# Layer 1 of a two-layer model as one causal stream: attention steps with projections between them

## The chip, the cores and the metric

The kernel runs on the 8 cores of one Trainium2 chip. Each core takes one sequence of the batch (2048 tokens of 1024 features) through the whole model, and no core talks to another. A time is the device time of the slowest core in microseconds (us). A core has TensorE (PE) for matmuls, VectorE (DVE), ScalarE (ACT) and GpSimd (POOL) for the rest, SyncE (SP), which here only issues DMAs, and 16 DMA engines.

## The reference

Two layers, each a mixer and an FFN with a residual and a layer norm behind each. Layer 0 is a linear attention with an MLP of 4096 and then a blockwise 4-bit quantized gated FFN of 2816. Layer 1 is what the change touches:

```python
# attention, 16 heads of 64, causal
qkv = x @ attn_W + attn_b
scores = einsum('bhki,bhqi->bhkq', k, q) / sqrt(64)     # masked where key > query
prob = softmax(scores, axis=keys)
x = layernorm(x + (combined @ out_W + out_b))
# token-mixing FFN
xr = mu_r * x + (1 - mu_r) * x_prev                     # x_prev: the token before
xk = mu_k * x + (1 - mu_k) * x_prev
out = sigmoid(xr @ W_r.T) * (square(relu(xk @ W_k.T)) @ W_v.T)
x = layernorm(x + out)
```

## The kernel before

Every engine has a program written out by hand, and all of them meet by semaphores: a helper records each event under a name ("mm attn v n" is the matmul that ends the values of attention step n), and `wait_ge` waits for such an event. An engine's work is done strictly in the order written, so the order of a program decides what stands behind what. Most of SBUF is one buffer, BIG, whose regions (G1 to G4, GV, WAB) change hands from stage to stage. PSUM is four tensors PSW[0..3] of two banks each; PS[i] and DB[j] are halves of them. x1, x2 and x3 are the activations after the first, second and third layer norm; "turned" is the DMA transpose that brings a tile of 128 tokens (16 tiles, tt; four blocks of 512 tokens, qc) into the layout with features on the partitions.

Layer 0 runs in stages and ends with the quantized FFN. PE works tile by tile (gate and up chains, L283 by the helper `chain`, then the down chain of the tile before), VectorE quantizes the hidden tile, SP transposes it. When the last gate chains are done, SP transposes x2 into G4 and GpSimd loads layer 1's weights with a cast from f32 to f16 (`l0_weight`, L1129).

Layer 1 then runs stage after stage, with a drain of the engines and a wait for all of them in between (`ends`, `begin`):

1. "qkv": 64 chains of 8 matmuls for Q and K (all of x), evicted by VectorE with the bias (L1008, L1012) over four banks; then 16 tiles of V, two banks each, evicted by copies (L1018).
2. "attn": 320 steps, ordered by pair of heads t, then query block qc, then key tile kt. A step is two score matmuls (L478, two heads side by side on 64 rows each), an exp by ScalarE (L658), on the diagonal a mask multiply by GpSimd (L1212), two value matmuls (L495) and two that sum the probabilities (L498). PE issues the scores of step n+2, then the values of step n. Four buffers hold probabilities. A unit is one (t, qc) with 4(qc+1) steps; units alternate between PSW[2] and PSW[3], and VectorE ends each with a reciprocal straight from PSUM (L1029) and a multiply (L1031).
3. "oproj": 16 tiles of 20 matmuls (8 x 2 of out_W, 2 that add x2 through the identity, 2 for the bias), statistics on VectorE (L751, L753), square root on ScalarE (L556), reciprocal and scale on VectorE (L772, L774), normalization on ScalarE (L667), transpose by SP (L1228) into G2. The mixed inputs of block 0 (L1049, L1052) are made between tiles. GpSimd meanwhile loads W_k, W_r and W_v with casts (L1097, 24 DMAs).
4. "mix", for each block qc: PE runs 8 chains for k and 4 double chains for r (128 matmuls), then 4 double chains for the output tiles (64 matmuls). ScalarE evicts with relu (L680) and sigmoid (L686). VectorE squares k (L1066), then makes the 16 mixed inputs of block qc+1, then does the four tiles' gating (L1080), residual (L1083), statistics and normalization (L760). The output is stored tile by tile.

The order on VectorE in the last stage, which the change rewrites:

```python
for qc in range(QC):
    ... 8 squares
    if qc + 1 < QC:
        mixes(qc + 1, 0, 16)
    for j in range(4):
        ... wait mm "mix o" tt; gating, residual, statistics, finish(tt - 1)
```

Of the kernel before, what the change touches and what calls it, by code (L numbers as in the profile page):

```python
# [6 lines left out]
F32 = mybir.dt.float32  # L7
# [18 lines left out]
BF = np.float16  # L26

# [41 lines left out]
def build_core_program(table, final):  # L69
# [29 lines left out]
    dscr("x2scr", [T, D])  # L99

    with contextlib.ExitStack() as ctx:
# [37 lines left out]
        OMU = sb("OMU", [128, 2 * FT], F32)  # L139
        BCT = [sb("bct0", [128, D], F16), sb("bct1", [128, D], F16)]  # L140
# [15 lines left out]
        l0_ld = {v: sig(f"{v}_loaded", 16) for v in ("Wq", "Wk", "Wv", "Wfq", "Wfk", "W1a", "W1b", "awqk", "awv")}  # L156
# [17 lines left out]
        y_st = [sig(f"y_stored{i}", 16) for i in range(4)]  # L174
# [35 lines left out]

        QKW = BIG[:, 49152:65536]
# [3 lines left out]
        YST = [WAB[:, i * 2048:i * 2048 + 2048].bitcast(F32) for i in range(4)]  # L215

        ident = cs["identb"]

        ORDER = ("ffn", "qkv", "attn", "oproj")
        BEFORE = {s: ORDER[i - 1] for i, s in enumerate(ORDER) if i}  # L220

        def begin(e, stage):

            if stage in BEFORE:
                for s in (pe_end, ac_end, dv_end):
                    e.wait_ge(s.at(BEFORE[stage]))

# [45 lines left out]
        def pe_program(h):  # L273
# [15 lines left out]

            def ends(stage):  # L290
                h.drain().then_inc(*pe_end.inc(stage))


# [154 lines left out]
            e.wait_ge(l0_ld["awqk"].at("all"))  # L448
            for i in range(64):
                qk, qc, t = i // 32, i // 8 % 4, i % 8  # L450
                if i < 4:
                    e.wait_ge(ac.at("ffn", "silu", 95))
                    e.wait_ge(dv.at("ffn", "h", 95))
                else:
                    e.wait_ge(dv.at("qkv", "qk", i - 4))
                e.wait_ge(x2_tr[qc].at("all"))
                chain([PS[i % 4][:, :]],
                      [blk(QKW, 8 * qk + ft, 1024, t * 128, t * 128 + 128) for ft in range(FT)],
                      [[blk(G4, ft, T, qc * CW, qc * CW + CW)] for ft in range(FT)]
                      ).then_inc(*mm.inc("qkv", "qk", i))  # L460
            e.wait_ge(l0_ld["awv"].at("all"))
            e.wait_ge(row_l0["abv"].at("all"))
            for tt in range(TT):
                b = (tt % 2) * 2
                e.wait_ge(dv.at("qkv", "qk", 63) if tt < 2 else dv.at("qkv", "v", tt - 2))
                chain([PS[b][:, :], PS[b + 1][:, :]],
                      [blk(G4, ft, T, tt * 128, tt * 128 + 128) for ft in range(FT)],
                      [[blk(WAB, ft, 1024, 0, 512), blk(WAB, ft, 1024, 512, 1024)] for ft in range(FT)],
                      (ones[0:1, 0:128], [BR[0:1, 0:512], BR[0:1, 512:1024]])).then_inc(*mm.inc("qkv", "v", tt))
            ends("qkv")  # L470
            begin(e, "attn")

            def scores(n):
                t, qc, kt, q0 = STEPS[n]
                if n >= 2:
                    e.wait_ge(ac.at("attn", "p", n - 2))
                for hd in range(2):
                    last = h.matmul(PSW[n % 2][:, hd * 512 + q0:hd * 512 + 512],  # L478
                                    blk(G2, t, T, kt * 128, kt * 128 + 128, hd * 64, hd * 64 + 64),
                                    blk(G1, t, T, qc * CW + q0, qc * CW + CW, hd * 64, hd * 64 + 64),  # L480
                                    start=True, stop=True)
                last.then_inc(*mm.inc("attn", "s", n))

            def values(n):
                t, qc, kt, q0 = STEPS[n]
                u = t * QC + qc
                if kt >= 4 * qc:
                    e.wait_ge(pl.at("attn", "mask", n))
                else:
                    e.wait_ge(ac.at("attn", "p", n))  # L490
                if kt == 0 and u >= 2:
                    e.wait_ge(dv.at("attn", "out", u - 2))
                o = PSW[2 + u % 2]
                for hd in range(2):
                    h.matmul(o[hd * 64:hd * 64 + 64, q0:512], vtile(kt)[:, t * 128 + hd * 64:t * 128 + hd * 64 + 64],  # L495
                             prob(n)[:, hd, q0:512], start=(kt == 0), stop=(kt == 4 * qc + 3))
                for hd in range(2):
                    last = h.matmul(o[hd * 64:hd * 64 + 64, 512 + q0:1024], G3[:, 0:64], prob(n)[:, hd, q0:512],  # L498
                                    start=(kt == 0), stop=(kt == 4 * qc + 3))
                last.then_inc(*mm.inc("attn", "v", n))  # L500
            scores(0)
# [5 lines left out]
            ends("attn")  # L507
            begin(e, "oproj")
            e.wait_ge(w_ld.at("oproj"))
            e.wait_ge(row_l0["outb"].at("all"))  # L510
            for tt in range(TT):
                pair = PSW[tt % 4]
                if tt >= 4:
                    e.wait_ge(ac.at("oproj", "ln", tt - 4))
                e.wait_ge(x2_ld[tt % 8].at("oproj", tt))
                chain([pair[:, 0:512], pair[:, 512:1024]],
                      [blk(G4, ft, T, tt * 128, tt * 128 + 128) for ft in range(FT)] + [ident[:, :]],
                      [[blk(WAB, ft, 1024, 0, 512), blk(WAB, ft, 1024, 512, 1024)] for ft in range(FT)]
                      + [[X2[tt % 8][:, 0:512], X2[tt % 8][:, 512:1024]]],
                      (ones[0:1, 0:128], [BR[0:1, 1056:1568], BR[0:1, 1568:2080]])).then_inc(*mm.inc("oproj", tt))  # L520

            e.wait_ge(w_ld.at("mix"))
            for qc in range(QC):
                e.wait_ge(dv.at("mix", "mixed", qc))
                for i in range(8):
                    n = qc * 8 + i
                    e.wait_ge(ac.at("mix", "k", n - 2) if n >= 2 else ac.at("oproj", "ln", 12))
                    chain([PS[i % 2]], [blk(G3, 8 + ft, 1024, i * 128, i * 128 + 128) for ft in range(FT)],
                          [[mixed(qc, 8 + ft)] for ft in range(FT)]).then_inc(*mm.inc("mix", "k", n))
                    if i % 2:  # L530
                        j = i // 2
                        tt = qc * 4 + j
                        e.wait_ge(ac.at("mix", "r", tt - 1) if tt else ac.at("oproj", "ln", 13))
# [886 lines left out]
```

## Time and profile before

| what | value |
|---|---|
| median of 3 runs | 2379.37 us (2377.65 to 2544.79) |
| profiled execution's own time | 2376.55 us |
| its span, slowest core (core 1) | 2375.0 us (cores: 2346.9 to 2375.0) |
| PE busy | 2029.0 us, 85% of the span, 10108 matmuls |
| VectorE busy | 1559.0 us, 66% |
| ScalarE busy | 707.5 us, 30% |
| GpSimd busy | 397.8 us, 17% |

The span is from the first to the last instruction of a core; the execution's own time is 1.55 us more. A busy share is an average over stages with different limits, so what an edit of one stage is worth has to be read from that stage. PE's busy time counts matmuls that run side by side once.

### The profile page before, as it was taken

How to read it: one execution, taken by the hardware profiler on the slowest of the kernel's cores; microseconds unless marked ns; L12 is line 12 of the kernel's file. 1: busy time of each engine (PE TensorE's matmuls, PEld its weight loads, DVE VectorE, ACT ScalarE, POOL GpSimd, SP SyncE). 2: the span in 40 equal slices, each digit the busy share in tenths (PEclk: the TensorE clock that was granted, in tenths of full speed). 3: DMA queues.
4: the chain of work that ended last, by engine and by line, in shares of the span. 5: the costliest groups of instructions: out<-in, count | busy, mean ns of one | idle time of the engine just before them, and what ended most of it. 6: DMA issues, size and time to landing. Idle time of an engine off the chain costs nothing.

```text
span 2375.0 us, 29621 instructions; the slowest of 8 cores (2346.9 to 2375.0 us)
## 1 busy us (share of the span) xinstructions
PE 2029.0 (85%) x10108; PEld 857.0 (36%) x10108; DVE 1559.0 (66%) x2317; ACT 707.5 (30%) x971; POOL 397.8 (17%) x529
## 2 busy tenths in 40 slices
PE   5897797697798989479999999969989889898787
PEld 1332344343343434133444444424432222233333
DVE  3788788376988888557788888834334444346665
ACT  1542323460302122011111222200019888623222
POOL 5221233023232323200000000010012332300000
PEclk9998898899898999787889999979999999999889
DMA  9984448558263545974111111192020000091001
GB/s 154 167 152 77 98 100 176 107 117 232 73 191 111 158 130 145 198 134 98 37 38 34 41 43 43 39 173 62 1 35 2 1 1 1 14 169 32 36 36 71
DMA packets 279795, 209.32 MB, mean 88 GB/s; under 512 B 224224, under 2 KB 228576, under 8 KB 278112
## 3 DMA queue, kind: packets, MB, share of 16 engines
q1 hardware_dynamic: 241632, 104.63, 21.1%
q0 software_dynamic: 38016, 102.80, 20.1%
q8 instruction: 84, 1.38, 0.2%
q14 instruction: 63, 0.52, 0.1%
HBM read 174.36 MB, written 38.27 MB: 90 GB/s over the span
## 4 chain that ended last, share of the span: by engine, by line
PE 38%; DVE 30%; ACT 8%; issue 8%; DMA 6%; SPq 6%; POOL 3%; DVEq 1%; POOLq 0%; ACTq 0%
PE ps L283 33%; ACT BIG L658 7%; DVE BST L751 4%; SPq L1253 3%; DVE QG L719 2%; DVE QSC L740 2%; SPq L1228 2%; DVE BIG L1052 2%; PE ps L495 1%; DVE QSC L942 1%; DVE QG L934 1%; DMA XST<-w_up 1%; DVE QSC L729 1%; DVE QSC L732 1%; DVE XST L734 1%
## 5 line engine op out<-in xcount | busy, mean ns | idle before, releaser
L283 PE MATMUL ps<-BIG 128*128 128x512 f16 x5568 | 1271.3, 390 | 211.5 <-DVE BIG L969 41.5
L283 PEld LDWEIGHTS ps<-BIG 128*128 128x128 f16 x5568 | 547.9, 100 | 913.1 <-issue 368.9
L404 PE MATMUL ps<-BIG 128*128 128x512 f16 x1024 | 232.5, 389 | 48.8 <-DMA BIG<-w2scr 44.3
L658 ACT ACTIVATE BIG<-ps 128x1024 f16<-128x1024 f32 (+1 forms) x320 | 259.5, 937 | 37.5 <-PE ps L478 37.4
L1029 DVE RECIPROCAL XST<-ps 128x512 f32<-128x512 f32 x32 | 107.5, 3358 | 171.2 <-PE ps L498 170.5
L1119 POOL TENSOR_TENSOR bct<-QSC,QG 128x1024 f16<-128x1024 f16 (+1 forms) x57 | 112.1, 1967 | 477.3 <-DVE QSC L740 462.7
L625 ACT ACTIVATE BIG<-ps,consts_f_s 128x512 f16<-128x512 f32 x128 | 87.4, 686 | 340.2 <-PE ps L283 339.7
L283 PE MATMUL ps<-BIG,KVN 128*128 128x512 f16 (+1 forms) x768 | 169.2, 384 | 20.0 <-DVE bct L991 19.1
L404 PEld LDWEIGHTS ps<-BIG 128*128 128x128 f16 x1024 | 100.7, 100 | 178.8 <-issue 67.8
L495 PE MATMUL ps<-BIG 128*64 128x512 f16 (+3 forms) x640 | 120.7, 371 | 21.8 <-POOL BIG L1212 20.3
L751 DVE BATCH_NORM_STATS2 BST<-ps 128x6 f32<-128x512 f32 x128 | 82.9, 690 | 74.7 <-PE ps L287 69.5
L478 PE MATMUL ps<-BIG 64*128 64x512 f16 (+3 forms) x640 | 115.9, 353 | 13.3 <-ACT BIG L658 11.2
L1212 POOL TENSOR_TENSOR BIG<-BIG,consts_b_s 128x256 f16<-128x256 f16 x128 | 84.2, 669 | 210.2 <-ACT BIG L658 209.1
L283 PEld LDWEIGHTS ps<-BIG,KVN 128*128 128x128 f16 x768 | 77.7, 102 | 112.0 <-issue 59.6
L498 PE MATMUL ps<-BIG 128*64 128x512 f16 (+3 forms) x640 | 114.9, 350 | 0.0
L556 ACT ACTIVATE BST<-BST,EPSC 128x1 f32<-128x1 f32 x96 | 28.1, 293 | 275.3 <-DVE BST L772 194.9
L1129 POOL DMA_DIRECT2D BIG<-awq x8 | 4.4, 586 | 506.2 <-PE ps L283 506.2
L478 PEld LDWEIGHTS ps<-BIG 64*128 64x128 f16 x640 | 36.4, 93 | 130.2 <-issue 130.2
L495 PEld LDWEIGHTS ps<-BIG 128*64 128x64 f16 x640 | 37.2, 106 | 87.9 <-issue 85.8
L556 ACT ACT_TABLE_LOAD x22 | 28.2, 1283 | 135.4 <-DVE BST L753 135.4
L719 DVE TENSOR_REDUCE QG<-XST 128x64 f32<-128x1024 f32 (+1 forms) x35 | 41.6, 1189 | 39.7 <-DMA XST<-w_down 24.5
L644 ACT ACTIVATE XST<-ps 128x512 f16<-128x512 f32 x32 | 19.1, 597 | 148.7 <-PE ps L283 148.6
(178 smaller groups left out, 2068.0 us busy)
## 6 DMA issues: line engine op xcount, KB each, us to landing
BIG<-w2scr SPq DMA_DIRECT2D x128, 256.0 KB, 4.5
wgoA<-bct POOLq DMA_DIRECT2D x33, 256.0 KB, 2.7
w2scr<-W POOLq DMA_DIRECT2D x32, 256.0 KB, 5.6
BIG<-W POOLq DMA_DIRECT2D x8, 1024.0 KB, 33.3
y<-BIG SPq DMA_DIRECT2D x16, 512.0 KB, 2.7
XST<-w_gate POOLq DMA_DIRECT2D x12, 512.0 KB, 10.0
XST<-w_up POOLq DMA_DIRECT2D x11, 512.0 KB, 6.0
ROT<-w_up POOLq DMA_DIRECT2D x11, 512.0 KB, 5.6
```

The source lines that it names most:

```text
L283: last = h.matmul(bank, lhs[j], rhs[j][b], start=(j == 0), stop=(j == n - 1 and extra is None))
L404: last = h.matmul(DB[j][half], blk(G3, k2, 512, j * 128, j * 128 + 128), blk(WAB, k2 % 8, 1024, half * 512, half * 512 + 512), start=(k2 = ...
L478: last = h.matmul(PSW[n % 2][:, hd * 512 + q0:hd * 512 + 512], blk(G2, t, T, kt * 128, kt * 128 + 128, hd * 64, hd * 64 + 64), blk(G1, t, ...
L495: h.matmul(o[hd * 64:hd * 64 + 64, q0:512], vtile(kt)[:, t * 128 + hd * 64:t * 128 + hd * 64 + 64], prob(n)[:, hd, q0:512], start=(kt == 0 ...
L498: last = h.matmul(o[hd * 64:hd * 64 + 64, 512 + q0:1024], G3[:, 0:64], prob(n)[:, hd, q0:512], start=(kt == 0), stop=(kt == 4 * qc + 3))
L625: h.activation(blk(G3, k2, 512), PSW[0 if tc else 3][:, k2 % 2 * 512:k2 % 2 * 512 + 512], AF.Gelu, bias=cols["b1"][:, k2:k2 + 1]).then_inc ...
L658: h.activation(prob(n)[:, :, q0:512], PSW[n % 2][:, :].rearrange("p (h c) -> p h c", c=512)[:, :, q0:512], AF.Exp).then_inc(*ac.inc("attn" ...
L719: h.tensor_reduce(QG[:, 0:ng], grp(x), axis=AX.X, op=ALU.max, apply_absolute_value=True).then_inc(*dv.inc())
L751: h.bn_stats(BST[:, b + 6 * i:b + 6 * i + 6], src[:, i * 512:i * 512 + 512]).then_inc(*dv.inc())
L1029: h.reciprocal(s, o[:, 512:1024]).then_inc(*dv.inc())
L1119: h.tensor_tensor(result_of(k)[:, 0:w].rearrange("p (g c) -> p g c", c=16), QSC[:, 2048:2048 + w].rearrange("p (g c) -> p g c", c=16), QG[ ...
L1212: h.tensor_tensor(p, p, cs["trimask"][:, :].unsqueeze(1).broadcast_to([128, 2, 128]), op=ALU.mult).then_inc(*pl.inc("attn", "mask", n))
```

## The change

Layer 1 is no longer in stages. Its weights are first cast into DRAM, four DMAs in each of 14 FFN tiles (seven weights of eight DMAs), and later loaded as f16 with two DMAs of 1 MB each; awq, awk and awv right after the last gate chains, the others by SP during attention. The units of attention are ordered by query block first. PE does Q, K and V of block 0 (24 items: 8 of Q, 8 of K, 8 halves of V tiles); those of block qc+1 are done between the steps of block qc, three a unit, each after the values of a step, in the two banks of PSW[3]. In block 3's steps eleven output projection tiles take that place, in two halves two steps apart; the other five follow after the last step. All units sum into PSW[2]: VectorE copies both halves to SBUF (`attended_out`), and does reciprocal (in place, in two halves) and product from there. Values of step n-1, not n, follow the scores of step n+2; six buffers hold probabilities. The deviations of the projection and of the last norm are made by GpSimd (add, then power -0.5) in place of ScalarE's square root and VectorE's reciprocal. In the mixing FFN PE does the input chains of block qc+1 before the output chains of block qc, k and r have two and two buffers, and VectorE's order is as shown.

PE, the stream and the mixing:

```diff
+            for i in range(16):
+                work(i)
             scores(0)
             scores(1)
+            for i in range(16, 24):
+                work(i)
             for n in range(len(STEPS)):
                 if n + 2 < len(STEPS):
                     scores(n + 2)
-                values(n)
+                if n:
+                    values(n - 1)
+                if n in WORK_AT:
+                    work(WORK_AT[n])
+                elif n in PROJECT_AT:
+                    project(PROJECT_AT.index(n), 0)
+                elif n - 2 in PROJECT_AT:
+                    project(PROJECT_AT.index(n - 2), 1)
+            values(len(STEPS) - 1)
+            for tt in range(11, TT):
+                project(tt, 0)
+                project(tt, 1)
...
+            mix_in(0)
+            for qc in range(1, QC):
+                mix_in(qc)
+                mix_out(qc - 1)
+            mix_out(QC - 1)
```

What an item and a unit's first values wait for, and where the items stand:

```diff
+            def work(i):
+                c, j = divmod(i, 24)
+                bank = PSW[3][:, i % 2 * 512:i % 2 * 512 + 512]
+                e.wait_ge(dv.at("l1", "out", i - 2) if i >= 2 else dv.at("mlp", "sum", TT - 1))
+                e.wait_ge(x2_tr[c].at("all"))
...
             def values(n):
...
+                if kt == 0:
+                    e.wait_ge(dv.at("attn", "o", u - 1) if u else dv.at("ffn", "sum", TT - 1))
...
+        PROJECT_AT = [N3 + 1 + round(i * 10.6) for i in range(11)]
+        WORK_AT = {LAST_OF[8 * qc + t] - 4 * (qc + 1) + 1 + s: None for qc in range(3) for t in range(8)
+                   for s in ((1, 2, 3), (1, 4, 6), (1, 5, 9))[qc]}
...
+        def project_pair(tt):
+            return PSW[3 if tt < 13 else tt - 13]
...
             def mix_in(qc):
...
                 e.wait_ge(dv.at("mix", "mixed", qc))
```

VectorE:

```diff
+            def attended_out(u):
+                e.wait_ge(mm.at("attn", "v", LAST_OF[u]))
+                h.tensor_copy(OC[u % 2], PSW[2][:, :]).then_inc(*dv.inc("attn", "o", u))
+                inverse_sum(u, 0)
...
+            for n in range(len(STEPS)):
+                t, qc, kt, q0 = STEPS[n]
+                u = qc * 8 + t
+                if kt == 1 and u:
+                    attended_out(u - 1)
+                    left = 2
+                if n in WORK_AT:
+                    out(WORK_AT[n])
+                elif n in PROJECT_AT:
+                    spread_half(PROJECT_AT.index(n), 0)
+                elif n - 2 in PROJECT_AT:
+                    spread_half(PROJECT_AT.index(n - 2), 1)
+                elif n - 7 in PROJECT_AT:
+                    scale_of("oproj", PROJECT_AT.index(n - 7))
...
+            for tt in range(11, TT):
+                spread_half(tt, 0)
+                spread_half(tt, 1)
+                mixes(0, (tt - 11) * 3, (tt - 11) * 3 + 3)
+                scale_of("oproj", tt)
+            mixes(0, 15, 16)
...
+            mixes(1, 0, 16)
+            squares(0)
+            for qc in range(1, QC):
+                squares(qc)
+                gated(qc - 1)
+                if qc + 1 < QC:
+                    mixes(qc + 1, 0, 16)
+            gated(QC - 1)
+            finish(TT - 1)
```

ScalarE and GpSimd:

```diff
+                if n - 9 in PROJECT_AT:
+                    projected(PROJECT_AT.index(n - 9))
...
+            for tt in range(14):
+                e.wait_ge(mm.at("ffn", "u", tt * 6 + 5))
+                l1_casts(tt * 4, tt * 4 + 4)
             e.wait_ge(mm.at("ffn", "u", 95))
-            l0_weight("awq", QKW, key="awqk")
-            l0_weight("awk", QKW[:, 8192:16384], key="awqk")
-            e.wait_ge(dv.at("ffn", "sum", TT - 1))
-            l0_weight("awv", WAB)
+            l1_weight("awq", WQ)
+            l1_weight("awk", WK)
+            l1_weight("awv", WV)
...
+                h.tensor_tensor(BST[:, b + 15:b + 16], BST[:, b + 14:b + 15], MHALF[:, 0:1], op=ALU.pow
+                                ).then_inc(*pl.inc(stage, "inv", tt))
```

## Rows read from the trace of the kernel before

**Rows 1.** Windows by stage, core 1: busy time of each engine (instructions), granted clock, DMA share, GB/s.
```profile
1400.00:1540.00 140.00, 131.03 (x635) 61.31 (x633) 118.56 (x183) 30.76 (x44) 0.00 (x0) 1.00 0.20 43
...
1587.00:1698.00 111.00, 110.25 (x511) 49.79 (x509) 51.08 (x71) 0.29 (x1) 4.47 (x8) 1.00 0.28 57
1698.00:1765.00 67.00, 65.55 (x288) 25.49 (x288) 20.61 (x34) 0.00 (x0) 0.00 (x0) 1.00 0.00 0
1765.00:2066.00 301.00, 266.47 (x1920) 83.78 (x1920) 126.17 (x64) 260.79 (x321) 88.34 (x136) 0.98 0.05 8
2066.00:2155.00 89.00, 79.33 (x323) 30.45 (x324) 46.35 (x106) 21.05 (x28) 12.73 (x24) 0.90 0.77 132
2155.00:2375.00 220.00, 171.76 (x767) 75.68 (x765) 135.28 (x267) 53.22 (x77) 0.00 (x0) 0.91 0.12 43
```

The busy times stand in the order PE, PE's weight loads, VectorE, ScalarE, GpSimd.

**Rows 2.** Timeline at the end of the FFN: start, duration, what, idle before it.
```profile
1557.39 12.93 SPq L1290 DMA_TRANSPOSE BIG<-BIG  x1
...
1574.77 122.47 PE L283 MATMUL ps<-BIG 128*128 128x512 f16 x556 [23.44 <-DMA BIG<-BIG]
```

**Rows 3.** Timeline in attention: two score pairs, and a unit's end.
```profile
1813.77 0.39 PE L478 MATMUL ps<-BIG 64*128 64x512 f16 x2
...
1814.64 0.39 PE L478 MATMUL ps<-BIG 64*128 64x512 f16 x2
...
2065.16 0.25 PE L498 MATMUL ps<-BIG 128*64 128x128 f16 x2
2065.58 3.36 DVE L1029 RECIPROCAL XST<-ps 128x512 f32<-128x512 f32 x1 [10.48 <-PE ps L498]
```

**Rows 4.** Groups of layer 1: busy us, mean ns | idle before, releasers.
```profile
L658 ACT ACTIVATE BIG<-ps 128x1024 f16<-128x1024 f32 x224 | 209.0, 1066 | 13.2 <-PE ps L478 13.1
L1029 DVE RECIPROCAL XST<-ps 128x512 f32<-128x512 f32 x32 | 107.5, 3358 | 171.2 <-PE ps L498 170.5
...
L1212 POOL TENSOR_TENSOR BIG<-BIG,consts_b_s 128x256 f16<-128x256 f16 x128 | 84.2, 669 | 210.2 <-ACT BIG L658 209.1
...
L1008 DVE TENSOR_SCALAR BIG<-ps,consts_f_s 128x512 f16<-128x512 f32 x32 | 23.8, 750 | 27.9 <-PE ps L283 27.9
...
L1018 DVE CAST BIG<-ps 128x512 f16<-128x512 f32 x32 | 20.6, 686 | 46.4 <-PE ps L287 46.4
```

**Rows 5.** Timeline of the output projection.
```profile
2080.79 0.60 PE L287 MATMUL ps<-BR,ones 1*128 1x512 f16 x2
...
2085.31 0.60 PE L287 MATMUL ps<-BR,ones 1*128 1x512 f16 x2
...
2089.44 11.48 SPq L1228 DMA_TRANSPOSE BIG<-BIG  x1
```

**Rows 6.** Timeline of the mixing, third block and the last tile.
```profile
2272.16 27.79 PE L283 MATMUL ps<-BIG 128*128 128x512 f16 x128 [1.35 <-ACT BIG L680]
...
2290.92 0.35 DVE L1049 TENSOR_SCALAR BIG<-BIG,consts_f_s 128x512 f16<-128x512 f16 x1
...
2309.03 1.29 DVE L1080 TENSOR_TENSOR ROT<-ps,BIG 128x512 f16<-128x512 f32 x2
2310.46 15.38 PE L283 MATMUL ps<-BIG 128*128 128x512 f16 x64 [10.52 <-DVE ROT L1080]
...
2317.86 1.29 DVE L1080 TENSOR_TENSOR ROT<-ps,BIG 128x512 f16<-128x512 f32 x2
2322.80 1.29 DVE L1080 TENSOR_TENSOR ROT<-ps,BIG 128x512 f16<-128x512 f32 x2
2327.60 34.69 PE L283 MATMUL ps<-BIG 128*128 128x512 f16 x160 [1.76 <-ACT BIG L680]
...
2365.88 1.29 DVE L1080 TENSOR_TENSOR ROT<-ps,BIG 128x512 f16<-128x512 f32 x2
```

**Rows 7.** Windows: core 1 in the FFN, and core 4 in Q, K and V.
```profile
1100.00:1200.00 100.00, 99.40 (x402) 43.36 (x401) 75.73 (x115) 18.68 (x27) 0.00 (x0) 0.81 0.18 38
...
1600.00:1750.00 150.00, 148.99 (x676) 63.43 (x675) 56.90 (x81) 0.00 (x0) 0.00 (x0) 1.00 0.04 13
```

More of the change, by code:

```diff
@@ L26 @@
 BF = np.float16
+L1W = ("awq", "awk", "awv", "out_W", "W_k", "W_r", "W_v")
 COLUMNS = (("bfq", FT), ("b1", MLP // 128), ("gq", FT), ("betaq", FT), ("gk", FT), ("betak", FT), ("abq", NH), ("abk", NH),
@@ L446, in pe_program, with scores @@
             downs(TT - 1)
[L448 to L451, printed above, removed]
+            def work(i):
[3 more added lines that the diff above has]
+                e.wait_ge(x2_tr[c].at("all"))
+                if j < 16:
+                    e.wait_ge(l1_ld["awk" if j // 8 else "awq"].at("all"))
+                    last = chain([bank], [blk(WK if j // 8 else WQ, ft, 1024, j % 8 * 128, j % 8 * 128 + 128) for ft in range(FT)],
+                                 [[blk(G4, ft, T, c * CW, c * CW + CW)] for ft in range(FT)])
+                else:
+                    tt, v0 = c * 4 + (j - 16) // 2, j % 2 * 512
+                    e.wait_ge(l1_ld["awv"].at("all"))
+                    e.wait_ge(row_l0["abv"].at("all"))
+                    last = chain([bank], [blk(G4, ft, T, tt * 128, tt * 128 + 128) for ft in range(FT)],
+                                 [[blk(WV, ft, 1024, v0, v0 + 512)] for ft in range(FT)],
+                                 (ones[0:1, 0:128], [BR[0:1, v0:v0 + 512]]))
+                last.then_inc(*mm.inc("l1", "work", i))
+            def scores(n):
+                t, qc, kt, q0 = STEPS[n]
+                if n < 2:
                     e.wait_ge(ac.at("ffn", "silu", 95))
@@ L454, in pe_program @@
                 else:
[L455 to L475, printed above, removed]
                     e.wait_ge(ac.at("attn", "p", n - 2))
+                e.wait_ge(dv.at("l1", "out", qc * 24 + 15))
                 for hd in range(2):
                     last = h.matmul(PSW[n % 2][:, hd * 512 + q0:hd * 512 + 512],
[L479 to L480 removed]
+                                    blk(KS, t, T, kt * 128, kt * 128 + 128, hd * 64, hd * 64 + 64),
+                                    blk(QS[qc % 2], t, CW, q0, CW, hd * 64, hd * 64 + 64),
                                     start=True, stop=True)
@@ L505, in pe_program, with mix_in @@
                     scores(n + 2)
-                values(n)
[L507 to L523, printed above, removed]
+                if n:
[10 more added lines that the diff above has]
+                project(tt, 1)
+            def mix_in(qc):
+                e.wait_ge(l1_ld["W_k"].at("all"))
                 e.wait_ge(dv.at("mix", "mixed", qc))
```

333 lines of the change are left out of this document (193 added, 140 removed).

## The prediction

> **What bounds the kernel now.** I read the stage windows first [rows 1]. TensorE is busy 110.25 of 111 us in the Q and K chains and 65.55 of 67 in V: those stages hold nothing to win but their PE time. What is lost is lost elsewhere, and the reader should look for four places.
> (a) Between the FFN and layer 1: the last transpose of the layer-0 FFN's hidden tile is issued at 1557.39, takes SP's queue 12.93 us while the casting loads of awq and awk fill the DMA engines, and PE gets going at 1574.77 after 23.44 us idle [rows 2].
> (b) Attention, 301 us for 320 steps. A full step takes PE 0.87 us where nothing is late (1813.77 to 1814.64) [rows 3]: three pairs of matmuls whose columns alone are 3 x 0.216 = 0.65 (511 matmuls in 110.25 us [rows 1]) and 0.22 around them. A diagonal quartet (512, 384, 256, 128 columns) then is 2.5 x 0.65 + 4 x 0.22 = 2.5 us. 192 full steps and 32 quartets are 167 + 80 = 247 us: 54 us of the 301 are ACT's pace, the masks and the first units. ACT's exp of 1024 columns is 1066 ns with its latency, and ACT is busy 260.79 of the 301 us against PE's 266.47 [rows 1, 4]: neither is a wide cover for the other.
> (c) Output projection, 89 us [rows 1] for 16 tiles of 4.52 us (2080.79 to 2085.31) = 72. The rest is the last unit's reciprocal ahead of it, and x3 transposes like the one of 11.48 us, while 24 casting loads fill the DMA engines [rows 5].
> (d) Mixing, 220 us with PE busy 172 [rows 1]. PE waits 10.52 us for the gating on VectorE, once in each of the first three blocks (2310.46 is the third) [rows 6]. Why: one block's mixed inputs take VectorE from 2290.92 to 2309.03 = 18.1 us, and the gating of the block before stands behind them, at 4.94 us a tile (2317.86 to 2322.80). PE needs 27.8 us for a block's inputs and 13.9 for its four output tiles, but a block lasts 55.4 (2272.16 to 2327.60).
>
> **The change, part by part.** The sum is made against the profiled execution's 2376.55 us, 2.8 under the median of 2379.37.
>
> *Weight casts into DRAM during the FFN, 56 DMAs, four a tile.* From 1400 to 1540 PE is busy 131.03 of 140 us with the DMA engines at 0.20 [rows 1]. An FFN tile is 88 matmuls' worth of gate chains and 44 of down, 28.6 us of PE, so some 31 us; four casts read 2 MB in it. The hidden tile's transposes have the next tile's gate chains, 19 us, as cover. Taken: 0. If the cover fails: up to 3 us on 14 tiles, +40. They can't help here, so no gain.
>
> *Loads of awq, awk, awv as f16.* They replace the casting loads of (a) in the same place, 6.3 MB written in place of 4.2, but read at half the width. I take the transpose to come through 4 us earlier; bounds -17 (no queue at all) and +5. -4.
>
> *Q, K, V of block 0 ahead, two PSUM banks in place of four.* 16 x 8 x 0.216 + 8 x 2.05 (half of V's 65.55/16 = 4.1 a tile [rows 1]) = 44.1; plus 0.6 for two scores and 1.6 because the third chain waits for an eviction that stands behind VectorE's last FFN tile (evictions themselves 750 ns [rows 4], under the 1.73 of a chain). 46.3 us. The first V eviction now waits for all transposes of x2; if they keep the pace of now, 15 of them from the last FFN transpose on, they end near 1611 (an estimate), the chains reach it near 1615: 0, at worst +6.
>
> *The stream* (72 work items and 11 projection tiles among 320 steps). Its PE time: 167 + 80 for the steps, 48 x 1.73 + 24 x 2.05 = 132 for the items, 11 x 4.52 = 50 for the tiles: 429. On top:
> - All units now share one PSUM accumulator, where two alternated. The first values of a unit wait until VectorE has copied 1024 columns of the unit before. The trace has no such copy; two of 512 take 2 x 686 ns [rows 4], so one of 1024 about 1.25. VectorE starts 0.42 after the last sums begin (2065.16 to 2065.58 [rows 3]), and PE would have used 0.3 to 0.5 of that time anyway: 1.3 us of stall, 31 times, +40. Between 0 (if the score in between and the queue hid it all) and 2 us each, +62. I take the middle because only one score of 0.32 lies in between.
> - In block 0 VectorE per unit: 1.25 + 3.4 (reciprocal 3358 ns, in halves) + 0.7 + 3 x 0.75 = 7.6, with gaps 8; PE 2.5 + 5.5 + 1.3 = 9.3. The last eviction stands ahead of the copy: 0.4 x 8 = +3.
> - Eleven normalizations of 1024 columns, 1.1 to 1.2 us like the exp, now go through ACT between exps; PE is two scores ahead of ACT and a full step leaves it no slack. The statistics, and after the multiplies of a unit the scale, come late on the same VectorE. 1 us each, +11 (0 to +25).
> - The masks' and ACT's waits of (b) are gone: values trail scores by three steps, and PE's own items are longer than ACT's lag. That is what pays for the rest.
> The stream: 429 + 54 = 483.
>
> *Tail: five tiles, statistics, mixed inputs of block 0.* From the end of the last values, VectorE: copy, reciprocals and product 5.6; then a tile is two statistics (0.69 each, as an eviction of as many columns [rows 4]), three mixed inputs of 18.1/16 = 1.12 and 0.4 of small ones, 5.2 us, against PE's 4.52. Tile 12 shares its bank pair with tile 11, whose normalization stands behind three mixed inputs: PE waits from 4.5 to 12.4. Then tiles 12 to 15 end at 30.5, VectorE is done with the last mixed input at 38.8. The third operand, GpSimd's x^-0.5 on 128x1: the trace has none; between VectorE's 0.2 us for 128x1 and the mask's 669 ns twice [rows 4], hidden by the mixed inputs. 38.8 us.
>
> These three, 46.3 + 483 + 38.8 = 568.1, stand against 567.7 before (1587 to 2154.7, where the first mixing chain starts): +0.4. The stream wins nothing: 54 us of lag in attention and 17 in the projection are traded for 54 of new stalls and 16 in the tail.
>
> *Mixing, one block ahead.* This is where I expect the loss. PE's order is in0, in1, out0, in2, out1, in3, out2, out3. VectorE's is mixes 1, squares 0, squares 1, gating 0, mixes 2, squares 2, gating 1, mixes 3, ... So mixes 2 stand behind gating 0, which waits for out0, which waits for in1: during in1 VectorE has only squares, and in2 waits for what it does afterwards. From PE's start of in0 (27.8 for an input block, +2 us at each restart after a long wait: 64 matmuls took 15.38 after the 10.52 us wait, 13.9 at full clock [rows 6]): in0 to 29.8, in1 to 57.6, out0's first tile 61.1, gating 0 to 79.9, mixes 2 to 98.0; in2 to 127.8, out1's first tile 131.3, gating 1 to 151.1, mixes 3 to 169.2; in3 to 199.0, first tile 202.5, gating 2 to 222.3, gating 3 starts its last tile at 237.1, and from there 9.1 us to the end as now (2365.88 [rows 6] to the span's end, 2375.0): 246.2 against 220.4. +25.8.
>
> Sum: -4 + 0.4 + 25.8 = +22: **2399 us**, 0.9% slower. About 2% is what a measurement of this kernel can tell from no change.
>
> **A rule weighed.** Core 4 runs Q, K and V at a granted clock of 1.00, that is 2.4 GHz, PE busy 148.99 of 150 us; core 1 sat at 0.81 in the FFN from 1100 to 1200, busy 99.40 us [rows 7]. The Trainium skill, "TensorE: Matmul & The Clock Gate", part 1, says that a die with several cores in dense matmuls is held to 13/16 of the clock while that load lasts. By that rule the denser stream would run as in rival 1; the QKV row speaks against it, the FFN row for it.
>
> **Rivals.**
> 1. *The lower clock holds in the stream* (slower). Matmul columns there are 320 steps' 174 us + items and tiles 182 = 356 us; at 0.81 in place of 1.00 each us of it gains 0.23. As long as in the FFN, 160 us: +37, 2436; all through: +82, 2481. For: PE has fewer gaps than attention's 266 of 301. Against: 1600 to 1750 denser still, at 1.00. Decides: more than some 120 us at 0.81. 0.08.
> 2. *The casts or the ACT insertions bite* (slower): FFN tiles of over 31.5 us, or projections' normalizations holding a score for 2 us: 2425 to 2440. For: 11.48 us transposes under casting loads [rows 5]. Against: 20 us cover. 0.14.
> 3. *The accumulator is no stall and the transposes come free*: -30 and -13, 2356. For: PE has a score to issue. Against: a copy over 1 us is longer than that. 0.14.
> 4. *The mixing overlaps as the change's words have it*: blocks of PE's 41.7 in place of 55.4, about 200 for the stage, 2353; with 3 below 2331. It would need in2 not to wait for mixes 2, for which nothing in the order speaks. 0.05.
>
> **How the numbers follow.** Forecast 0.59 (2375 to 2425 of its own). Range: down to rival 3, up to rivals 1 and 2's lower halves: 2355 to 2445. Faster by over 2% needs 3 and 4 together: 0.04. Slower by over 2% (above 2427): 0.18. Within: 0.78.
>
> **What would show it.** In the profile after: PE waits of about 1.3 us, some 31, at the first values of a unit, released by a VectorE copy of 1024 columns near 1.25 us; about 8 us before the second of the five tail tiles; two PE waits of 26 to 28 us in the mixing, released by a mixed input; mixing about 246 us; granted clock near 1.00 in the stream; FFN tiles unchanged at 31 us. I am wrong if the two long waits are missing, if the stream is well off 483 us, or if the FFN has stretched.

## The result and the profile after

The changed kernel takes 2457.72 us in the median of five runs (2454.68 to 2595.5), the kernel before 2377.65 in the same comparison: a ratio of **1.0341 [1.0319, 1.0362]**, 80 us slower. I had forecast 2399 and a range up to 2445. In some runs of either kernel the cores of one die are held back against the other's for the whole run; such runs enter no ratio, and of the first experiment below a single run was left, so it has none.

The page of the changed kernel:

```profile
span 2453.8 us, 29710 instructions; the slowest of 8 cores (2411.2 to 2453.8 us)
...
PE 2027.0 (83%) x10108; PEld 844.9 (34%) x10108; DVE 1597.9 (65%) x2350; ACT 695.4 (28%) x931; POOL 435.3 (18%) x599
```

The cores differ by 40 us, so the first step is to cut every core's span at the same instructions. The table gives means over the eight cores, in us, with the extremes where they differ by more than 3. "Pause" runs from the first transpose of an FFN input tile to the first sum of the down chains on VectorE.

| stage | before | after | difference |
|---|---|---|---|
| start to first FFN input transpose | 1030.8 (1025.1 to 1036.6) | 1031.7 (1019.1 to 1043.9) | +0.9 |
| pause: from there to the first down sum | 74.2 (72.9 to 76.3) | 86.3 (74.4 to 96.0) | +12.1 |
| first to last down sum | 471.6 (465.7 to 481.4) | 462.0 (460.6 to 464.8) | -9.6 |
| last down sum to first score | 177.9 | 31.1 | -146.8 |
| first score to last values | 299.7 | 535.2 (532.6 to 537.2) | +235.5 |
| last values to mixing's first relu | 92.3 (89.5 to 95.2) | 45.5 | -46.8 |
| first relu to end | 214.9 | 240.8 | +25.9 |

The three stages of the stream make +41.9, the mixing +25.9, the FFN's start +12.1. The -9.6 of the FFN itself has two parts: PE's wait ahead of the last down chain, for transposes beside the weight loads, is 14.3 us where it was 21.8 (means), and cores 0 and 1 of before sat at a granted clock of 0.81 there and took 481 us, the other six 466 to 472. The slowest core of after (core 4) also came to the FFN late, at 1043.9 against core 1's 1030.1 before, and had 94.7 us in the second row.

**Windows** of core 4, columns as in [rows 1]: an FFN stretch, the chains ahead of the scores, blocks 0 to 3, the tail, the mixing.

```profile
1400.00:1540.00 140.00, 131.42 (x636) 61.95 (x635) 120.43 (x183) 26.50 (x39) 8.00 (x16) 0.99 0.34 69
...
1604.00:1652.00 48.00, 45.01 (x196) 18.44 (x195) 19.14 (x32) 3.30 (x4) 1.33 (x2) 0.96 0.37 92
1652.00:1735.00 83.00, 71.65 (x398) 26.11 (x396) 54.94 (x53) 21.87 (x32) 20.93 (x30) 0.96 0.00 1
1735.00:1840.00 105.00, 96.03 (x588) 33.10 (x584) 61.65 (x58) 51.84 (x65) 24.12 (x32) 1.00 0.00 1
1840.00:1975.00 135.00, 124.83 (x778) 41.09 (x778) 61.38 (x57) 81.79 (x98) 20.75 (x32) 1.00 0.05 17
1975.00:2168.00 193.00, 167.15 (x983) 52.31 (x982) 62.16 (x76) 121.44 (x137) 29.54 (x54) 0.95 0.19 49
2168.00:2210.00 42.00, 26.44 (x102) 9.42 (x101) 30.63 (x58) 6.02 (x5) 3.71 (x10) 0.83 0.27 73
2210.00:2454.00 244.00, 172.04 (x768) 75.78 (x766) 129.65 (x239) 36.67 (x49) 19.04 (x32) 0.86 0.10 36
```

The first row answers to the first of [rows 1]: once the FFN runs, it keeps its pace with the casts beside it (131.42 busy of 140, 131.03 before). In the stream PE is idle for 26 of 193 us in block 3 and 11 of 83 in block 0, and in those two blocks the granted clock stands at 0.95 and 0.96, not at 1.00. These are means of two levels, 2.4 and 1.2 GHz. Behind a wait of 3.06 us (shown below, at 2054.89) stand, on the same core:

```profile
2055.80:2059.00 3.20, 3.20 (x12) 0.88 (x11) 0.00 (x0) 1.73 (x2) 0.00 (x0) 0.50 0.56 118
2059.20:2072.70 13.50, 12.05 (x79) 3.79 (x76) 2.89 (x5) 9.41 (x12) 3.33 (x6) 1.00 0.10 19
```

Eight such stretches at half clock, six of them in block 3 and two in block 0, make 27 us of this core's stream. No wait of PE in the stream is longer than 3.1 us. The tail's 0.83 is of the same kind: 17 us at half clock in two stretches.

**PE's waits** of core 4 from 1400 on (who waited for whom: us in all, times, longest) name what was idle:

```profile
PE ps L290 <- DVE BIG L1087: 60.4, 3, 26.7
PE ps L477 <- ACT BIG L689: 24.9, 44, 3.1
PE ps L290 <- DMA BIG<-BIG: 17.7, 1, 17.7
PE ps L495 <- DVE XST L1048: 15.2, 16, 1.5
PE ps L495 <- DVE BIG L1048: 15.1, 15, 1.8
PE ps L290 <- ACT BIG L682: 7.7, 1, 7.7
```

L1087 is a mixed input, L689 the exp that frees a score bank, L1048 the copy of the accumulator: 16 + 15 waits of 30.3 us together. L682 is the normalization of a projection tile, the wait in the tail. The DMA wait is that of [rows 2], 23.44 us before.

**The mixing**, answering to [rows 6], where the wait before the output tiles was 10.52:

```profile
2209.57 5.80 PE L290 MATMUL ps<-BIG 128*128 128x512 f16 x19 [7.82 <-DVE BIG L1087]
...
2270.16 1.29 DVE L1143 TENSOR_TENSOR ROT<-ps,BIG 128x512 f16<-128x512 f32 x2 [5.86 <-PE ps L290]
2283.24 1.29 DVE L1143 TENSOR_TENSOR ROT<-ps,BIG 128x512 f16<-128x512 f32 x2
2288.37 0.75 DVE L1087 SCALAR_TENSOR_TENSOR BIG<-BIG,OMU 128x512 f16<-128x512 f16 x1
2305.17 0.75 DVE L1087 SCALAR_TENSOR_TENSOR BIG<-BIG,OMU 128x512 f16<-128x512 f16 x1
2306.18 44.32 PE L290 MATMUL ps<-BIG 128*128 128x512 f16 x192 [25.84 <-DVE BIG L1087]
...
2377.25 23.08 PE L290 MATMUL ps<-BIG 128*128 128x512 f16 x100 [26.75 <-DVE BIG L1087]
```

Gating (L1143) from 2270.16, then mixed inputs to 2305.17, then PE after 25.84 us idle: this is the order that the prediction read from the code, and both waits are there. The stage takes 244.2 us from its first matmul (2209.57 to 2453.8), against 246.2 forecast and 220.3 before.

**The FFN's start** I had not looked at. Core 4 of after, then core 1 of before:

```profile
1066.88 42.54 SPq L1361 DMA_TRANSPOSE BIG<-wgoB  x1
...
1108.29 1.92 POOL L1267 DMA_DIRECT2D awq_f<-awq  x4 [26.63 <-PE ps L290]
...
1094.58 13.19 PE L290 MATMUL ps<-BIG 128*128 128x512 f16 x56 [4.83 <-DVE XST L1012]
1126.87 11.53 PE L290 MATMUL ps<-BIG 128*128 128x512 f16 x44 [19.10 <-DMA BIG<-BIG]
```

```profile
1052.61 26.52 SPq L1276 DMA_TRANSPOSE BIG<-wgoB  x1
...
1080.34 25.63 PE L283 MATMUL ps<-BIG 128*128 128x512 f16 x100 [3.35 <-DVE XST L991]
```

The first down chains need the FFN's down weights, of which one transpose of 1024 x 2560 brings all but the last 256 columns. It took 22.0 to 26.5 us on the cores of before, and takes 32.6 to 42.5 now, while the first casts into DRAM run. PE before went through 100 matmuls where it now has 56, a wait of 19.10 us for the DMA, and 44.

### The profile page after: what moved, and what is told of

It reads as the page before. It is cut to its first block, busy times and chain, and to the rows that moved or that the text cites. A ratio compares the mean times of both kernels' runs of the same rounds, so it can differ in the third digit from the quotient of the medians.

```text
span 2453.8 us, 29710 instructions; the slowest of 8 cores (2411.2 to 2453.8 us)
## 1 busy us (share of the span) xinstructions
PE 2027.0 (83%) x10108; PEld 844.9 (34%) x10108; DVE 1597.9 (65%) x2350; ACT 695.4 (28%) x931; POOL 435.3 (18%) x599
## 4 chain that ended last, share of the span: by engine, by line
PE 41%; DVE 31%; DMA 8%; SPq 7%; issue 7%; ACT 3%; POOL 2%; DVEq 1%; POOLq 0%; ACTq 0%
PE ps L290 32%; DVE BST L765 4%; SPq L1338 3%; PE ps L495 3%; DMA BIG<-BIG 3%; PE ps L477 3%; DMA XST<-w_up 2%; DVE QG L733 2%; DVE QSC L754 2%; ACT BIG L689 2%; PE ps L499 2%; SPq L1361 2%; DVE XST L741 1%; DVE XST L748 1%; DVE QSC L743 1%
## 5 line engine op out<-in xcount | busy, mean ns | idle before, releaser
L290 PEld LDWEIGHTS ps<-BIG 128*128 128x128 f16 x5568 | 539.8, 100 | 975.0 <-issue 416.0
L689 ACT ACTIVATE BIG<-ps 128x1024 f16<-128x1024 f32 (+1 forms) x320 | 267.5, 900 | 245.1 <-PE ps L477 243.9
L406 PE MATMUL ps<-BIG 128*128 128x512 f16 x1024 | 237.2, 393 | 43.4 <-DMA BIG<-w2scr 38.8
L290 PE MATMUL ps<-BIG,KVN 128*128 128x512 f16 (+1 forms) x768 | 160.5, 369 | 24.3 <-DVE bct L1012 23.4
L406 PEld LDWEIGHTS ps<-BIG 128*128 128x128 f16 x1024 | 101.5, 101 | 177.4 <-issue 69.6
L477 PE MATMUL ps<-BIG 64*128 64x512 f16 (+3 forms) x640 | 115.9, 358 | 25.9 <-ACT BIG L689 24.9
L1287 POOL TENSOR_TENSOR BST<-BST,EPSC 128x1 f32<-128x1 f32 x32 | 13.5, 423 | 370.9 <-DVE BST L767 221.3
L583 ACT ACTIVATE BST<-BST,EPSC 128x1 f32<-128x1 f32 x64 | 18.7, 293 | 171.2 <-DVE BST L793 143.4
L671 ACT ACTIVATE bct<-ps 128x512 f16<-128x512 f32 x32 | 19.1, 597 | 163.3 <-PE ps L290 163.2
L1129 DVE TENSOR_TENSOR BIG<-BIG 128x512 f16<-128x512 f16 x32 | 13.2, 424 | 79.4 <-ACT BIG L699 79.4
L294 PE MATMUL ps<-BR,ones 1*128 1x512 f16 x192 | 63.3, 382 | 0.0
```

Of the source, the lines that this page charges most:

```text
L290: last = h.matmul(bank, lhs[j], rhs[j][b], start=(j == 0), stop=(j == n - 1 and extra is None))
L294: last = h.matmul(bank, extra[0], extra[1][b], start=False, stop=True)
L406: last = h.matmul(DB[j][half], blk(G3, k2, 512, j * 128, j * 128 + 128), blk(WAB, k2 % 8, 1024, half * 512, half * 512 + 512), start=(k2 = ...
L689: h.activation(prob(n)[:, :, q0:512], PSW[n % 2][:, :].rearrange("p (h c) -> p h c", c=512)[:, :, q0:512], AF.Exp).then_inc(*ac.inc("attn" ...
```

## The experiments

Each is the changed kernel with the edit shown, timed against the kernel before on the same chip. The theory: four costs of different size and place, the mixing's order, the casts at the FFN's start, ACT's normalizations, and the shared accumulator. The rival theory: one cause for all, a denser stream at a lower clock. The number of a kernel is the median of all its runs.

**Mixing, another order on VectorE.**

```
 for qc in range(1, QC):
+    if qc + 1 < QC: mixes(qc + 1, 0, 16)
     squares(qc)
     gated(qc - 1)
-    if qc + 1 < QC: mixes(qc + 1, 0, 16)
```

> The changed kernel with one edit on VectorE: the mixed inputs of block qc+1 are made before the squares of block qc and the gating of block qc-1, not behind them. Theory (the mixing loses because mixes 2 and 3 stand behind a gating that itself waits for PE): the two PE waits of 26.7 us on a mixed input vanish, the mixing takes about 185 to 190 us from its first matmul in place of 246, the ratio to the kernel before falls from 1.034 to about 1.010. Rival (VectorE is simply full in the mixing, the order doesn't matter): the waits move to the gating and the mixing stays above 220 us, ratio 1.025 or more.

```profile
2158.21 142.06 PE L290 MATMUL ps<-BIG 128*128 128x512 f16 x650 [7.83 <-DVE BIG L1087]
```

Its window over the stage:

```profile
2158.00:2346.00 188.00, 168.17 (x768) 75.17 (x768) 128.73 (x240) 36.66 (x49) 18.91 (x32) 0.95 0.13 47
```

Both are of core 0, the first its PE in the timeline: 650 matmuls in one go where there were two waits of 26 us. From the first relu to the end six cores take 183.7 or 183.8 us, against 240.8; two run at a lower clock and take 212.6. Its fastest run took 2380.22 us; what it shows is the stage, 57 us shorter. The two cores are 2 and 3, here core 2 in the FFN and in the mixing:

```profile
1115.00:1215.00 100.00, 99.21 (x402) 43.24 (x401) 76.46 (x117) 18.69 (x27) 5.29 (x11) 0.81 0.30 61
2220.00:2360.00 140.00, 140.00 (x535) 57.99 (x534) 77.59 (x150) 28.74 (x39) 9.04 (x16) 0.81 0.07 27
```

**Mixing, the order of before** on VectorE and PE, all else as changed:

```
-for qc in range(1, QC): mix_in(qc); mix_out(qc - 1)
+for qc in range(QC): mix_in(qc); mix_out(qc)
-for qc in range(1, QC): squares(qc); gated(qc - 1); mixes(qc + 1)
+for qc in range(QC): squares(qc); mixes(qc + 1); gated(qc)
```

> The changed kernel with the mixing back in the order of before on both engines: PE does in(qc), out(qc); VectorE squares qc, mixed inputs qc+1, gating qc. Everything ahead of it stays changed. Theory (the mixing's order alone costs 26 us): from the first relu to the end 215 us again in place of 240.8, ratio about 1.023. Rival (the longer mixing comes from other parts of the change, the deviation on GpSimd or the two output buffers): it stays near 240 us, ratio 1.034.

```profile
2247.02 43.69 PE L290 MATMUL ps<-BIG 128*128 128x512 f16 x192 [10.52 <-DVE ROT L1141]
```

2434.93 us, ratio 1.0241 [1.0174, 1.0309]. The stage is 217.7 us on every core, 23.1 less than 240.8, and the 10.52 us of [rows 6] are back. Together the two runs put 23.1 of the 25.9 us on the order: PE's order "one block ahead" costs 23 us with `mixes` last on VectorE and saves 34 (217.7 to 183.8) with `mixes` first. The other 2.8 us (217.7 against 214.9 before) belong to the rest of the change, of which no run parts the deviation on GpSimd from the fewer buffers.

**Casts two tiles later**, five a tile:

```
-for tt in range(14):
+for tt in range(2, 14):
     e.wait_ge(mm.at("ffn", "u", tt * 6 + 5))
-    l1_casts(tt * 4, tt * 4 + 4)
+    l1_casts((tt - 2) * 5, min((tt - 2) * 5 + 5, 56))
```

> The changed kernel with the weight casts issued behind the gate chains of FFN tiles 2 to 13, five a tile, in place of tiles 0 to 13, four a tile. Theory (the first casts meet the big transposes of the down weights, which the first down chain needs): the first of those transposes takes SP 22 to 27 us again in place of 33 to 43, the time from the first input transpose to the first down sum is 73 to 76 us on all cores in place of 74 to 96, ratio 1.026. Rival (the spread of that stage comes from elsewhere): it stays at up to 96 us, ratio 1.034.

```profile
1046.91 23.90 SPq L1361 DMA_TRANSPOSE BIG<-wgoB  x1
```

The same core, an FFN stretch:

```profile
1100.00:1200.00 100.00, 99.22 (x402) 43.24 (x400) 79.01 (x121) 18.70 (x27) 7.26 (x15) 0.81 0.43 72
```

2451.19 us, ratio 1.0304 [1.0225, 1.0382]. The transpose is back at 21.1 to 27.4 us and the pause at 72.4 to 77.7 on all cores: the casts are the cause. The ratio is not told from 1.0341, though: cores 2 to 5 of this profile pass the FFN in 474.9 to 477.2 us where no core of after took more than 464.8. The second row shows PE busy 99.22 of 100 us at a granted clock of 0.81, as core 1 of before [rows 7]. On cores 2 and 3 the mixing also took 259.6 and 259.8. This is no price of the shorter pause. With the casts where the changed kernel has them, cores at 0.81 in the FFN (470 to 476 us) stand in five other profiles: four cores in each of the two mixing experiments and in the one of the normalizations, two in each of those of the shifted item and of the projection, among them cores with pauses of 90 to 100 us. The profile of after happens to have none.

**Normalizations on VectorE** for the eleven projection tiles in the stream, straight from PSUM:

```
-ACT:     if n - 9 in PROJECT_AT: projected(tt)
+VectorE: if n - 7 in PROJECT_AT: wait for POOL's inverse deviation of tt
+             h.tensor_scalar(x3_row(tt), project_pair(tt), mean, inv, subtract, mult)
```

> The changed kernel, but the eleven projection tiles in the stream are normalized by VectorE straight from PSUM (subtract mean, multiply) in place of ScalarE; the five tail tiles stay on ScalarE. Theory (ScalarE's 1.2 us between exps holds the scores): PE's waits on the exps in block 3 fall from 18.5 us to about 6, block 3 from 193 to 180 us, ratio 1.029. Rival (block 3 is long because of the lower granted clock, 0.95, or PE's own switching between forms): block 3 shortens by less than 4 us.

```profile
L1113 DVE TENSOR_SCALAR BIG<-ps,BST 128x1024 f16<-128x1024 f32 x11 | 14.5, 1316 | 7.7 <-POOL BST L1295 7.7
```

```profile
PE ps L480 <- ACT BIG L692: 3.1, 13, 0.4
PE ps L498 <- DVE BIG L1049: 4.2, 4, 1.8
```

2436.87 us, ratio 1.026 [1.0202, 1.0318]. The stream takes 507.2 to 512.1 us, 25 less, and block 3 170 on core 7, ten less than expected. The group is that of the eleven tiles, 1316 ns each where ACT took 1216; the waits are those of block 3 on core 7: PE waits 3.1 us for exps where the changed kernel has this (core 4, same block):

```profile
PE ps L477 <- ACT BIG L689: 18.5, 21, 3.1
```

The timeline of core 4 (after) shows one such insertion. ACT's exp, then the normalization, and the score that follows waits for the exp behind it:

```profile
2052.62 1.20 ACT L682 ACTIVATE BIG<-ps,BST 128x1024 f16<-128x1024 f32 x1 [1.97 <-DVE BST L795]
...
2054.89 0.39 PE L477 MATMUL ps<-BIG 64*128 64x512 f16 x2 [3.06 <-ACT BIG L689]
```

ACT stood idle 1.97 us for a 128x1 value of VectorE, with exps queued behind. So this insertion costs its own 1.2 us and the wait for its scale, and the 1.2 GHz stretch shown above follows it. In the mean of the eleven, PE's wait for exps is 1.4 us each (18.5 less 3.1).

**The first item of a unit one step earlier**, so that it lies under VectorE's copy:

```
-for s in ((1, 2, 3), (1, 4, 6), (1, 5, 9))[qc]
+for s in ((0, 2, 3), (0, 4, 6), (0, 5, 9))[qc]
-if kt == 1 and u: attended_out(u - 1)
+if kt == 0 and u: attended_out(u - 1)
```

> The changed kernel, blocks 0 to 2: the first of a unit's three work items moves one step ahead, right behind the last values of the unit before, and VectorE does its copy of that unit's sums one step earlier, ahead of the item's eviction. Theory (the single accumulator costs 0.8 to 1.5 us a unit, 24 us in blocks 0 to 2 by the trace): the copy runs under the item, PE's waits on it fall from 30 us to 7 (block 3 keeps its own), first score to last values shrinks from 535 to about 512, ratio 1.024. Rival (the wait is only moved, since VectorE is late in block 0 anyhow): less than 8 us.

```profile
PE ps L477 <- ACT BIG L689: 24.0, 29, 4.0
...
PE ps L495 <- DVE XST L1048: 3.1, 4, 0.8
PE ps L495 <- DVE BIG L1048: 2.4, 3, 0.8
```

2416.91 us, ratio 1.0142 [1.0081, 1.0203]. Waits for the copy (core 7) fall from 30.3 to 5.5 us, and the stream from 535 to 500, by 35: ten more than the waits, where 512 was expected. The exps' 24.0 stay, which parts the two costs. The ratio fell by 0.0199, some 47 us, of which 35 are the stream's; the profiled executions' slowest cores are 38.4 apart (2453.8 and 2415.4). The rest lies ahead of layer 1 and is no part of the edit.

**No projection in the stream**: all 16 tiles follow it, over four bank pairs, their weights loaded ahead.

```
-PROJECT_AT = [N3 + 1 + round(i * 10.6) for i in range(11)]
+PROJECT_AT = []
-return PSW[3 if tt < 13 else tt - 13]
+return PSW[(tt + 3) % 4]
```

> The changed kernel with all sixteen output projection tiles behind the last attention step, in turn over the four PSUM pairs as in the kernel before; W_k, W_v and W_r loaded ahead of them. Theory (projection tiles between exps win nothing: 4.9 us each as PE goes, 23 us of exp delay on top, and a tail with a single bank pair): block 3 takes 8 x 14.3 = 114 us in place of 193, last values to first relu 16 x 4.53 + 6 = 79 us in place of 45.5, together 45 us less, ratio 1.015. Rival (the stream hides statistics and normalization that then come out in the open): the two together within 10 us of now, 1.030 or more.

2406.53 us (2398.27 in the profiled execution), ratio 1.0091 [1.0055, 1.0126]: the stream takes 457.7 (77.5 less), from there to the first relu 79.6 (34.1 more). A tile costs 7.0 us in the stream and adds 3.1 behind it; that is less than PE's 4.5 for a tile, because with four bank pairs the tail also loses its two waits of 7.7 and 7.8 us.

**Together.** Two kernels join these edits: the first has order, casts, VectorE's normalizations and the shift, the second has all projection behind the stream in place of the normalizations.

> Four edits together: mixed inputs ahead of the gating, casts from FFN tile 2, normalization of the stream's projection tiles on VectorE, first item moved under the copy. If the terms add up (57 + 12 to 20 + 25 + 23 us): about 2457 - 120 = 2337, ratio 0.983. If they hide each other, 0.995 or more.

> As the run with the four edits, but with all projection tiles behind the stream in place of the normalization on VectorE: by the sum 2457 - 57 - 16 - 23 - 45 = 2316, ratio 0.974. Rival (both ways of taking the normalization out of the exps' way are worth the same): 0.983 like the other.

2321.29 us, ratio 0.9707 [0.9499, 0.9916], and 2300.36 us, 0.9653 [0.9586, 0.972]. Stream 474.3 and 422.6, first relu to end 184.3 and 182.1, tail 45.4 and 79.7. The first one's interval is wide; the second is faster by more than 2%.

The stream of the first parts waiting from clock, since it has the same matmuls as the changed kernel. Means over the eight cores in us, from the first score to the end of the last values:

| kernel | stream | PE idle | PE busy | time at 1.2 GHz |
|---|---|---|---|---|
| changed | 535.4 | 57.5 | 477.9 | 31.1 |
| normalizations on VectorE | 510.7 | 41.9 | 468.8 | 10.7 |
| first item a step earlier | 500.3 | 30.0 | 470.3 | 20.5 |
| first joint kernel | 474.5 | 13.2 | 461.3 | 0 |

Core 4, the changed kernel and the first joint one:

```profile
1635.10:2168.00 532.90, 476.55 (x2813) 158.91 (x2814) 244.95 (x248) 279.95 (x332) 96.68 (x150) 0.97 0.08 22
```

```profile
1609.40:2083.90 474.50, 461.33 (x2812) 155.98 (x2811) 255.90 (x249) 267.80 (x321) 93.03 (x150) 1.00 0.09 26
```

Of the 61 us, 44 are idle time and 17 are busy time. Work at 1.2 GHz takes twice as long, so 31.1 us of it explain 15.5 of the 17. The rival theory thus holds for a part of the stream's loss only, and for that part in another form: the clock was lower where the stream had waits, not where it was dense.

**Two accumulators in block 3**, where the projection left its bank pair free, on top of the second:

```
+def sums(u): return PSW[3 if u >= 24 and u % 2 == 0 else 2]
-e.wait_ge(dv.at("attn", "o", u - 1))
+e.wait_ge(dv.at("attn", "o", u - (2 if u >= 24 else 1)))
```

> The four-edit version with the projection behind the stream, plus two accumulators in block 3, where the work items have left their two banks free: units of block 3 alternate between them, values wait for the copy of the unit before the last. Theory (the remaining 6.4 us of waits on the copy are the single accumulator's): they vanish, first score to last values 422.5 to 416 us, ratio 0.963. Rival (PE is bound by the exps' pace there anyhow): 2 us or less.

Core 5, stream and tail, and its wait for exps:

```profile
1601.00:2018.00 417.00, 411.42 (x2590) 137.77 (x2588) 223.68 (x204) 265.89 (x321) 84.72 (x128) 1.00 0.05 16
2018.00:2098.00 80.00, 79.86 (x343) 30.34 (x344) 50.07 (x103) 19.34 (x17) 11.82 (x32) 1.00 0.44 100
```

Its block 3:

```profile
1905.60:2018.30 112.70, 108.52 (x764) 33.07 (x762) 43.38 (x32) 107.23 (x127) 20.68 (x32) 1.00 0.12 38
```

```profile
PE ps L480 <- ACT BIG L695: 4.8, 23, 0.3
```

2296.71 us, ratio **0.9649 [0.9604, 0.9695]**, by the ratio alone not told from the one before; the stream is 5.4 us shorter on every core. PE is busy 411.42 of 417 us at a granted clock of 1.00. From the last down sum to the last values that is 31.2 + 417.2 = 448.4 us, where the kernel before has 177.9 + 299.7 = 477.6: interleaving attention with the chains is worth 29 us once nothing in it waits. With the copy in the way, but no tile in the stream (31.7 + 457.7 = 489.4), it costs 12; with the shift alone (31.0 + 422.6) it is worth 24.

**Loads of awk and awv held** until the last hidden tile of the FFN is transposed:

```
+e.wait_ge(hq_tr.at("ffn", TT - 1))   # ahead of l1_weight("awk", WK)
```

> As the run before, and GpSimd holds the loads of awk and awv until the last hidden tile of the FFN is transposed; awq goes out at once. Theory (the last hidden tile's transposes stand behind the weight loads): PE's wait of 17 us ahead of the last down chain falls to 6 or less, ratio 0.958. Rival (the loads then come too late and PE waits for awk, or for x2's transposes, instead): 0.963 or more.

```profile
1551.46 12.35 PE L293 MATMUL ps<-BIG 128*128 128x512 f16 x44 [5.91 <-DVE BIG L783]
1572.90 17.27 PE L293 MATMUL ps<-BIG 128*128 128x512 f16 x69 [9.09 <-DMA BIG<-BIG]
```

Ratio 0.9627 [0.9559, 0.9695], not told from the one above. Both are of core 4. The wait ahead of the last down chain (its 44 matmuls) falls from 16.8 to 5.9 us, as the theory had it, but 9.1 appear behind it, ahead of layer 1's first chain, where DMAs from BIG to BIG are the transposes of x2: the rival's wait. The first score comes 39.9 us after the last down sum in place of 31.2: 456.5 + 39.9 = 496.4 against 463.2 + 31.2 = 494.4. Nothing is won.

## Why the prediction was wrong

**The mixing (+25.8): right.** Stage +23.9 by its first matmul, +25.9 by the first relu, two waits of 25.84 and 26.75 us, and both experiments put them on `mixes` standing behind the gating. The order alone is worth 23.1. My rival 4 is out.

**The weight loads (-4): right in kind, priced a little low.** The wait fell from 23.44 to 17.73 us on the slowest cores, and by 7.5 in the mean.

**The casts (0): failed.** The step weighed them against the hidden tile's transposes with 19 us of gate chains as cover. That cover held: FFN tiles kept their pace. What I left out was the other transfer in the same stretch: the down weights' transpose, whose reader follows it closely, met the first casts. It costs 12 us in the mean of the cores and up to 22 on one (96.0 against 74.2). The first half of rival 2 named casts, but on 14 tiles; it happened once, at the start.

**The stream's +0.4: failed, by its prices of ACT's normalizations, of PE's own work and of the clock.** The sum 46.3 + 483 + 38.8 = 568.1 stands against 48 + 516 + 42 = 606 in the windows of core 4. The 483 were 429 of PE's work and 54 of stalls, all at the full clock. The 516 are 460 busy and 56 idle, so the stalls nearly came out, but by luck, and the work did not:
- *Normalizations:* 11 forecast, 25 measured by taking them off ACT: some 16 of PE's waits, which is 1.4 us each and not 1, and 9 of PE's busy time, as the time at 1.2 GHz falls from 31 to 11 us. This is the second half of rival 2.
- *The accumulator:* 40 forecast as 31 stalls of 1.3 us. The stalls came 31 times, at 0.98, from a copy of 1222 ns (1.25 estimated): 30.3. Hiding 24.8 of them gave 35, the clock again. Rival 3, no stall, is out.
- *ACT's lag in attention:* taken as gone. Off the normalizations' way PE still waits 9.5 us for exps. Ten too many for the accumulator and ten too few here cancel in the sum.
- *PE's own work:* 429 forecast. The first joint kernel has the same matmuls at 1.00 and is busy 461.3 us, of which 17 lie ahead of the stretch that the 429 are for: 444, or 15 more. The projection's halves are 4.4 of these (2.46 us against 2.26), block 3's steps 5 (108.52 busy against 8 x (12 x 0.87 + 2.5) = 103.5); where the rest lies stays open.
- *The clock:* I priced the stream at 1.00. Rival 1, a held 0.81, did not come in it. What came were stretches at 1.2 GHz, 27 us of them on core 4 with waits of 1 to 3 us about them, and none where the waits were taken away. They cost some 15 us of busy time. So a us of waiting taken out shortened the stream by about 1.4 (61 for 44).
- *Block 0:* 83 us against 77.4 (units of 9.63, within 9.3 to 9.7, and two of 11.3 and 12.2 at the lowered clock). *Tail:* 41.9 against 38.8, with its waits of 7.74 and 7.82 us near the 7.9 and 8 forecast, and 1.2 GHz behind them.

The Trainium skill, "TensorE: Matmul & The Clock Gate", part 1, has a die with three cores in dense matmuls held to 13/16 of the clock. The traces agree on the level: 0.81 in the FFN on some cores, and in the mixing on cores 2 and 3 of the first experiment, with 140.00 busy of 140 us. They do not agree on the whole die: cores 0 and 1 ran their mixing at 0.96. In the stream no profile shows it, at 411 busy of 417 us on core 5.

**Sizes together:** the miss of the forecast is 59 us. Slowest core against slowest core, the stream with its two ends is 37 of it, the casts 19 (12 in the mean), and a start of the FFN 14 us later. The FFN itself is 17 us shorter there: 6 by the weight loads' wait, and most of the rest because core 1 of before sat at 0.81 and core 4 of after did not, which is luck. Why a core comes to the FFN anywhere between 1010 and 1044 us stays open, as does which cores fall to 0.81 in the FFN (in each profile they came in pairs of neighbours, 0 and 1, 2 and 3, and so on); both lie outside the edit, and both weigh about as much as one of its terms.

My range was too narrow on the upper side because I bounded each cost by its own length. The waits in the stream were followed by stretches at half clock, which made PE's own work longer.

## What to carry to other kernels

When two streams are merged, put a filler of the second exactly where the first hands a buffer back (35 us for one step's shift, 25 of them waits), and put nothing on the engine that frees the score banks which itself waits for a third engine. When an engine works a block ahead, the engine that feeds it must produce the next block before it consumes the last: the same PE order was worth +23 or -34 us by that alone. For added DMA traffic look for the transfer with the least time to its reader in the whole stretch, not for the one that repeats.

## What the hardware showed that I had not expected

- A transpose of 1024 x 2560 out of DRAM took 22.0 to 26.5 us before and 32.6 to 42.5 with the first casts of weights into DRAM beside it.
- GpSimd's x^-0.5 on 128x1 is no small operation beside an addition of the same shape; VectorE's product waits for it. Groups of core 4 after:

```profile
L1290 POOL TENSOR_TENSOR BST<-BST,MHALF 128x1 f32<-128x1 f32 x11 | 6.1, 551 | 1.6
L1287 POOL TENSOR_TENSOR BST<-BST,EPSC 128x1 f32<-128x1 f32 x11 | 2.6, 237 | 116.2 <-DVE BST L1070 116.2
```

- A PE 99% busy for 417 us ran at a granted clock of 1.00. One 87% busy, with gaps of 1 to 3 us (block 3 of after), had a mean of 0.95: most of it at 2.4 GHz, and six stretches at 1.2 GHz.
- A granted clock of 0.81 was held by two cores of a die in dense matmuls while the other two ran theirs at 0.96 (cores 2 and 3 against 0 and 1 in the mixing of the first experiment).
